# Loading two of the five image pieces by ScalarE's DMA queue

**Profiler page.** How to read it: one execution, slowest core, us unless ns; L and a number is a source line. 1 busy time by engine, 2 the same in 40 slices (tenths; PEclk the granted TensorE clock), 3 DMA queues, 4 the chain that set the end, 5 groups by cost and what they waited for, 6 DMA issues and landing times.

```text
span 446.7 us, 12198 instructions; the slowest of 8 cores (442.8 to 446.7 us)
## 1 busy us (share of the span) xinstructions
PE 389.7 (87%) x5416; PEld 265.2 (59%) x5416; DVE 273.8 (61%) x362; ACT 163.9 (37%) x206; POOL 59.1 (13%) x53
## 2 busy tenths in 40 slices
PE   0569999999999999999999989789898487978795
PEld 0436777777568756776546537534545276867674
DVE  2797966699996668460394141254655888585631
ACT  1062243243243432512001000147753956575720
POOL 0379900000000000005000000000000240330000
PEclk9988999999999999999999998999999786796999
DMA  8710070000000000841000000000022100001012
GB/s 214 233 56 2 1 295 1 1 1 2 1 1 1 1 4 1 233 145 61 1 0 1 1 1 1 1 0 1 11 51 74 48 4 3 3 3 24 4 26 56
DMA packets 13519, 17.59 MB, mean 39 GB/s; under 512 B 9882, under 2 KB 11258, under 8 KB 12440
## 3 DMA queue, kind: packets, MB, share of 16 engines
q1 hardware_dynamic: 12488, 15.38, 11.4%
q10 hardware_dynamic: 976, 1.38, 1.1%
HBM read 14.18 MB, written 1.49 MB: 35 GB/s over the span
## 4 chain that ended last, share of the span: by engine, by line
PE 77%; ACT 7%; DVE 7%; issue 4%; DMA 4%; SPq 0%; ACTq 0%; DVEq 0%
PE psum L869 38%; PE psum L988 13%; PE psum L936 5%; PE psum L1001 4%; DMA x_raw<-x 4%; PE psum L1286 4%; PE psum L1053 4%; ACT dist L1555 3%; PE psum L1223 3%; PE psum L1081 2%; DVE dist L1919 1%; PE psum L1189 1%; DVE hat L1933 1%; ACT xm L1391 1%; PE psum L951 1%
## 5 line engine op out<-in xcount | busy, mean ns | idle before, releaser
L869 PE MATMUL psum<-terms,u 64*64 64x512 f32 (+2 forms) x1792 | 169.2, 531 | 4.2 <-ACT seam L1408 3.0
L869 PEld LDWEIGHTS psum<-terms,u 64*64 64x64 f32 x1792 | 112.4, 134 | 51.2 <-issue 31.5
L1555 ACT ACTIVATE dist<-psum 128x1024 f32<-128x1024 f32 x36 | 36.7, 1031 | 17.3 <-PE psum L1189 11.1
L1711 DVE TENSOR_TENSOR terms<-xm 128x1024 f32<-128x1024 f32 x32 | 40.4, 1362 | 0.1
L1717 DVE TENSOR_TENSOR psum<-mid,psum 128x1024 f32<-128x1024 f32 x16 | 19.7, 1228 | 33.3 <-PE psum L869 33.3
L1711 DVE TENSOR_TENSOR terms<-sm 128x1024 f32<-128x1024 f32 x32 | 37.3, 1227 | 0.0
L1425 ACT ACTIVATE sm<-psum 128x1024 f32<-128x1024 f32 x16 | 18.9, 1180 | 41.3 <-PE psum L869 41.3
L1431 ACT ACTIVATE xm<-xm 128x2048 f32<-128x2048 f32 x8 | 15.4, 1925 | 49.8 <-DVE xm L1728 49.8
L1919 DVE TENSOR_SCALAR dist<-dist 128x2048 f32<-128x2048 f32 (+1 forms) x20 | 23.4, 1168 | 14.9 <-ACT dist L1555 14.6
L988 PE MATMUL psum<-ht,w3s 64*64 64x512 f32 (+1 forms) x288 | 31.9, 585 | 0.0
L1189 PE MATMUL psum<-offs,sels 64*64 64x64 bf16 (+2 forms) x480 | 19.0, 260 | 13.3 <-ACT dist L1555 8.7
(11 more groups left out here) (166 smaller groups left out, 482.2 us busy)
## 6 DMA issues: line engine op xcount, KB each, us to landing
raw<-x SPq DMA_DIRECT2D x4, 1024.0 KB, 11.9
x_raw<-x SPq DMA_DIRECT2D x3, 1024.0 KB, 11.8
w3s<-w SPq DMA_DIRECT2D x1, 2304.0 KB, 7.7
x1t<-own_raw SPq DMA_DIRECT2D x32, 32.0 KB, 1.9
w4s<-w ACTq DMA_DIRECT2D x1, 864.0 KB, 5.5
x_raw<-x SPq DMA_DIRECT2D x1, 768.0 KB, 16.4
out<-outt SPq DMA_DIRECT2D x12, 64.0 KB, 2.4
woffs<-woff SPq DMA_DIRECT2D x1, 576.0 KB, 9.5
```

Source lines behind the costliest of these rows:

```text
L869: mm = pe.matmul(to[out_part, region, PAIR_W * k:PAIR_W * (k + n_rows)], u4[part, i, v, ky, :], of, start=start, stop=not start, skip_grou ...
L1555: act.activation(dist_at(s, (n,)).rearrange("p n b a f -> p (n b) (a f)"), psum[:, at:at + 2, :], ACT.Abs).then_inc(dist_abs, 1)
L1711: dve.tensor_tensor(ring_terms(n, v), a, c, op).then_inc(main_made[v], 1)
```

**Timings so far.**

- time, median of 3 runs: 447.64 us (446.81 to 447.96)
- the profiled execution's own time: 448.51 us
- span of its slowest core (of all: 442.8 to 446.7): 446.7 us
- granted TensorE clock over the span, by core: 0.948 to 0.966
- TensorE busy: 389.7 us, 87%
- VectorE busy: 273.8 us, 61%
- ScalarE busy: 163.9 us, 37%
- GpSimd busy: 59.1 us, 13%
- share of the chain of waits that is the image's load: 4%

**Task.**

```
x = x + net(group_norm(x))            # x: 2 x 64 x 128 x 128 f32, 32 groups
    # net: 4 convolutions 3x3 at full size, 4 at half, 4 at quarter size,
    #      with strided 1x1 shortcuts, then two 2x2 deconvolutions and skip sums
x = x + deform_conv(group_norm(x))    # offsets by a 3x3 convolution,
    # bilinear samples at 9 taps, then a 64 x 64 product for each tap
```

**Change tried.** Of the five pieces, the second and the fourth are issued by ScalarE, on its own queue, between the group table and the first weights; SyncE issues the first, third and fifth. ScalarE waits for the first piece as well as for the last before it issues the later weights.

```diff
-            for q, (r0, r1) in enumerate(X_PIECES):
+            for q, (r0, r1) in list(enumerate(X_PIECES))[0::2]:
                 sp.dma_start(x_raw[:, r0:r1], x[:, r0:r1]).then_inc(x_in[q], 16)
             for dst, src in ((idents, ident), (boffs, boff), (masks, mask_table), (picks, pick_table)):
                 sp.dma_start(dst[:], src).then_inc(c_in, 16)
...
             act.dma_start(gmats[:], gmat).then_inc(gmat_in, 16)
+            for q, (r0, r1) in list(enumerate(X_PIECES))[1::2]:
+                act.dma_start(x_raw[:, r0:r1], x[:, r0:r1]).then_inc(x_in[q], 16)
             act.dma_start(w4s[:, 0], w4[:, 0]).then_inc(w4_in[0], 16)
 
             act.wait_ge(borders, 1)
             act.activation(gn[:, 19:20], zeros[:, 0:1], ACT.Sqrt)
 
+            act.wait_ge(x_in[0], 16)
             act.wait_ge(x_in[-1], 16)
             act.dma_start(w4s[:, 1:], w4[:, 1:]).then_inc(w4_in[1], 16)
```

**Forecast.** It took the 16 DMA engines as the limit of the first 25 us. 447.6 plus 1.5 us for later statistics, less a little for inexact turn-taking, gave 448.9 us, between 446.8 and 450.8.

**Outcome.** The edit hardly moved the run time (+0.20%).

| | before | after |
|---|---|---|
| time by ratio of the undisturbed runs (of 32 runs each) | 1 | 1.0020 (95% interval 1.0010 to 1.0029) |
| in us, on the median of before, 447.64 | 447.64 | 448.5 (448.1 to 448.9), worked out from the ratio |
| the profiled execution's own time | 448.51 | 448.67 |
| span of its slowest core | 446.7 | 446.8 |
| second piece in use by VectorE, mean of the 8 cores | 12.81 | 14.64 |

The plain median of the 32 runs after the change, 461.2 us, is not used: half of them ran with a lower clock on some cores, which the ratio leaves out.

A forecast was written before the change was run, and what follows sets the result against it.

The forecast's parts named there:

- The order of landing: Image load: queues alternate by packet; first piece near 8.5 us as before, second with third 6.8 us later, about 15.2.
- The statistics: VectorE after the second piece: twelve tiles in a row, three times 2.5 us, ending at 22.6 instead of 21.1.
- No bandwidth gained: First 25 us, DMA engines full at 303 to 316 GB/s: a second queue only changes the order of landing.
- The late weights: First weights behind the image: last piece about 0.9 us earlier; GpSimd starts about 20, needs 4.7 us, ready before convolution.
- That a shift passes to the end: Chain from statistics through normalisation to TensorE: a later end of the statistics reaches the kernel's end, 1.5 us.
- strongest way to the other side: TensorE's gap of about 3 us before group sums: clock recovers early, saving 2 us, 446.9 us; no separate chance given.

**Why the prediction held, and which of its steps did not.**

It said slower by 1.3 us, 448.9 us, with a chance of 0.49 for slower by over 0.3% and 0.42 for a difference within 0.3%. Measured were 0.9 us, 448.5 us, 0.2%: slower, inside the range, and of the two likely outcomes the one that it held for a little less likely.

**Main cause.** The second piece of the image landed later, and VectorE, which takes the pieces in order, waited for it with twelve tiles still to do. It was in use at 14.64 us instead of 12.81 (mean of the cores), and the statistics ended 0.9 us later. Behind them another 0.6 us was added, where VectorE's small operations waited for GpSimd, and 0.5 us came back by the clock in the first convolution; 0.9 us is what the kernel lost. That the landing of this piece sets the end is supported by four kernels, compared by the mean span of four of the cores with the kernel before on the same chip (each difference with a standard error of 0.3 to 0.4 us). With the first weights ahead of the second piece it was in use at 17.9 us, and the spans were 2.7 us longer. With the second piece issued only after the third had landed it was in use at 18.0 us, and they were 3.0 us longer. With each piece halved between the two queues, so that they land in order, the spans were 0.2 us longer, and with only the weights late and one queue 0.2 us shorter. The changed kernel did not run beside these four, and 0.2 us with an error of 0.4 is not far enough from 0.9 to prove by itself that halving removes the whole loss.

**The order of landing.** The prediction said that the two queues take turns by packet, that the first piece lands as before, near 8.5 us, and the second together with the third 2.1 MB or 6.8 us later, at 15.2. The first was in use at 7.96 us (mean), the second at 14.64, 6.7 us later, and the third within 0.2 us of it on the slowest core. This step was right; it was anchored on one core, whose first piece was 0.8 us later than the mean of the cores in the kernel before (8.49 to 7.67 us).

**The statistics.** It said that twelve tiles in a row of 7.5 us end at 22.6, 1.5 us late. They took 7.2 us and ended at 21.86, 0.9 us late. This term of the sum was too large by 0.6 us: 0.3 us from the three lots taken at 2.5 us each, and the rest from the core that it started from.

**No bandwidth gained.** It said that a second queue buys none. From 8 to 16 us the rate was 308 and 333 GB/s beside 303 and 316, and the image was in 1.0 us earlier (mean), where 0.9 was forecast for the weights that moved behind it. Right.

**The late weights.** It said that GpSimd gets them at about 20 us, needs 4.7 us and is ready in time. They were there at 18.87 on the slowest core and done at 23.5, before the first convolution matmul at 29.7. So they came in time, as forecast. But the sum put the stretch from the end of the statistics to the normalisation at its old length, and it took 4.49 us instead of 3.93 (means of the cores). GpSimd now works beside VectorE's small operations there, and some of those took 0.34 to 0.51 us instead of 0.16 to 0.22. On the slowest core (timeline):

```profile
25.21 0.59 POOL L712 TENSOR_TENSOR u<-w4s 128x192 f32<-128x192 f32 x1
25.38 0.43 DVE L1681 SCALAR_TENSOR_TENSOR gn<-gn 128x1 f32<-128x1 f32 x1
25.87 0.59 POOL L714 TENSOR_TENSOR u<-u,w4s 128x192 f32<-128x192 f32 x1
25.96 0.51 DVE L1685 SCALAR_TENSOR_TENSOR gn<-gn 128x1 f32<-128x1 f32 x1 [0.15 <-DVE gn L1681]
```

This is GpSimd's work on the next convolution's weights, begun at 23.90, and not on the late first ones. So most of the 0.6 us is a second price of the late statistics, which now run into that work. With two queues and the first weights early the stretch was 4.53 us. With only the weights late it was 4.45 us, but there other operations waited, beside the work on the first weights, so the likeness of the two numbers says nothing of a common cause.

**That a shift passes to the end.** This was the step that was too simple. Of the 1.5 us at the normalisation 0.9 were left at the first sum and at the end. The mechanism is the one that the prediction named as its strongest way to the other side: TensorE sits idle before the group sums (1.9 to 3.3 us; 0.4 to 1.2 before, where it was idle at all), the clock falls and recovers early, and the convolution starts at full clock. It happened, but on 4 of 8 cores in the trace, and on one of these, the slowest core, the clock fell again in the convolution. On those four it took 13.4 us from the normalisation to the first sum, on the other four 14.3, as before the change (14.4). Half of the cores times 0.9 us is the 0.5 that was given back, not 2 us. With the gap filled by more matmuls on zeros no core fell early, and the kernel took 461.1 us instead of 458.9 on the same chip; but the traces show only 0.3 to 0.8 us of these 2.1 us up to 58 us from the start, and where the rest goes is open.

So the direction and the main cause were right, and the size came out close in part by luck: two errors of the sum, 0.6 us too much at the statistics and 0.6 us left out behind them, cancelled, and the give-back that it had put into a rival made the difference of 0.4 us.

**What to carry to other kernels.**

When a load is cut into pieces that are used in order, put neighbouring pieces on different queues only if both queues' turns keep that order: two pieces that share the engines land together, at the time of the later one, and the work that could have started on the first is lost. Halving every piece between the queues keeps the order, though here it gained nothing over one queue, and a small transfer ahead of a large one on a shared set of engines can hold it back by far more than its bytes are worth (here 3.2 us for 0.9). Where several cores run the same program, compare the mean of all of them: one core's start of an instruction was up to 2.7 us from another's, more than the effect.

**What the runs showed of the hardware.**

- A small transfer seems to cost a queue turns by its packets, not its bytes. With 0.29 MB of weights ahead of it on its queue the second piece was in use 3.2 us later than without (17.85 and 14.64 us, on two chips), where the bytes are worth 0.9 us. The Trainium skill (DMA: Bandwidth & Descriptors, Queues, rings and completion order) says that each engine goes round the queues that have work and switches only at packet boundaries; the landing times agree, though they do not show the single turns.
- An operation of VectorE on a single column with two inputs took 0.58 us instead of 0.16 beside a GpSimd operation of 0.59 us. A chain of such small operations is where GpSimd is felt, 0.5 to 0.6 us in all here, though each of them moves next to nothing.
- TensorE's granted clock fell to half (1.2 of 2.4 GHz) for 3.4 to 6.8 us at the first convolution in all 8 cores of the kernel before, after TensorE had been mostly idle (on the slowest core from 26.5 to 31.8 us). In the two traces of the changed kernel TensorE was idle for 1.8 to 3.4 us ahead of the second lot of fillers. On 4 and 6 of 8 cores the clock fell in that lot, and filler matmuls paid for it: the lot took 5.2 to 6.6 us there, and 3.7 us at full clock. The idle time alone does not tell which core falls, as 2.7 to 3.2 us of it left the other 6 cores at full clock.
